# A fused two-layer graph kernel: new order of the prologue, byte checks at the turn, and the place of the last wait for stores

**Trace summary.** How to read it: one execution, slowest core, us unless ns; L and a number is a source line. 1 busy time by engine, 2 the same in 40 slices (tenths; PEclk the granted TensorE clock), 3 DMA queues, 4 the chain that set the end, 5 groups by cost and what they waited for, 6 DMA issues and landing times.

```text
span 1246.9 us, 33861 instructions
## 1 busy us (share of the span) xinstructions
PE 1216.6 (98%) x14866; PEld 968.3 (78%) x14866; DVE 910.2 (73%) x1281; ACT 166.1 (13%) x562; POOL 144.9 (12%) x271
## 2 busy tenths in 40 slices
PE   6899999999999999999999999999999999999997
PEld 5799999989989988888888888888788544444443
DVE  9899998897897788778877787778677554553322
ACT  7580030020021002001100120001100100000000
POOL 3211111111111111111111111100000000000000
PEclk9999999999999999999999999999999999999999
DMA  9999999999999999999999998831110673953402
GB/s 189 119 179 166 177 174 174 177 184 174 166 178 161 148 151 160 148 138 158 140 135 123 149 118 91 77 44 35 36 36 2 207 266 109 367 215 137 168 35 69
DMA packets 105863, 177.06 MB, mean 142 GB/s; under 512 B 8608, under 2 KB 41568, under 8 KB 105712
## 3 DMA queue, kind: packets, MB, share of 16 engines
q0 software_dynamic: 38944, 75.06, 56.0%
q1 hardware_dynamic: 39520, 79.74, 18.7%
q10 hardware_dynamic: 27248, 20.06, 5.3%
HBM read 326.31 MB, written 49.84 MB: 302 GB/s over the span
## 4 chain that ended last, share of the span: by engine, by line
PE 77%; DVE 2%; issue 0%; ACT 0%; DVEq 0%
PE fp_bank L1518 19%; PE fp_bank L1490 15%; PE fp_bank L1461 14%; PE fp_bank L1459 14%; PE fp_bank L1463 14%; DVE fp_seen L1148 1%; PE fp_bank L1508 1%; PE fp_bank L1544 1%; PE fp_bank L1500 0%; DVE fp_both L1128 0%; DVE fp_ef L1423 0%; DVE fp_xin L1175 0%; ACT fp_values L946 0%; DVE fp_ef L1428 0%; DVEq L1147 0%
## 5 line engine op out<-in xcount | busy, mean ns | idle before, releaser
L1128 DVE SCALAR_TENSOR_TENSOR fp_both<-fp_rise,fp_pair,fp_a 128x1024 f32<-128x1024 f32 x511 | 630.6, 1281 | 168.7 <-issue 167.3
L1459 PE MATMUL fp_bank<-fp_ef,fp_both 128*128 128x129 f16 x4096 | 715.2, 219 | 7.7 <-DVE fp_both L1128 4.9
L1461 PE MATMUL fp_bank<-fp_ef,fp_both 128*128 128x129 f16 x4096 | 715.7, 223 | 0.0
L1463 PE MATMUL fp_bank<-fp_ef,fp_both 128*128 128x129 f16 x4096 | 715.1, 218 | 0.0
L1459 PEld LDWEIGHTS fp_bank<-fp_ef,fp_both 128*128 128x128 f16 x4096 | 396.7, 97 | 22.7 <-issue 9.2
L1461 PEld LDWEIGHTS fp_bank<-fp_ef,fp_both 128*128 128x128 f16 x4096 | 399.2, 97 | 13.2
L1463 PEld LDWEIGHTS fp_bank<-fp_ef,fp_both 128*128 128x128 f16 x4096 | 407.9, 100 | 0.0
L1065 POOL DMA_DIRECT2D fp_a<-in_adjG x256 | 136.0, 534 | 679.2 <-DMA fp_a<-in_adjG 370.9
L1490 PE MATMUL fp_bank<-fp_a,fp_values 128*128 128x512 fp8e4 x896 | 211.6, 379 | 0.0
L1518 PE MATMUL fp_bank<-fp_a,fp_values 128*128 128x512 fp8e4 x832 | 183.2, 379 | 0.0
L1518 PEld LDWEIGHTS fp_bank<-fp_a,fp_values 128*128 128x128 f16 x832 | 81.4, 98 | 94.3
(11 more groups left out here) (125 smaller groups left out, 431.0 us busy)
## 6 DMA issues: line engine op xcount, KB each, us to landing
fp_a<-in_adjG POOLq DMA_DIRECT2D x256, 256.0 KB, 36.2
a_scratch<-fp_a SPq DMA_DIRECT2D x144, 256.0 KB, 25.4
fp_a<-a_scratch SPq DMA_DIRECT2D x52, 512.0 KB, 6.1
fp_both<-a_scratch SPq DMA_DIRECT2D x20, 512.0 KB, 7.1
fp_xin<-in_x ACTq DMA_DIRECT2D x8, 512.0 KB, 27.0
x_scratch<-fp_xin ACTq DMA_DIRECT2D x8, 512.0 KB, 26.7
fp_ef<-x_scratch POOLq DMA_DIRECT2D x2, 2048.0 KB, 18.3
out<-fp_ef ACTq DMA_DIRECT2D x16, 256.0 KB, 2.3
```

The source lines that it names most:

```text
L1128: nc.vector.scalar_tensor_tensor(out=both[:, n % MASKS, jj, :, :].rearrange("p w k -> p (w k)").bitcast(F32), in0=rise[:, i % 2, :], scala ...
L1459: nc.tensor.matmul(acc(i, t), hi, ef[:, j, 0, :], start=fresh, stop=False, skip_group_check=True)
L1461: nc.tensor.matmul(acc(i, t), hi, ef[:, j, 1, :], start=False, stop=False, skip_group_check=True)
L1463: last = nc.tensor.matmul(acc(i, t), lo, ef[:, j, 0, :], start=False, stop=False, skip_group_check=True)
```

**Starting point.**

| what | before |
|---|---|
| time, median of 3 | 1249.84 us |
| the profiled execution's own time | 1248.69 us |
| its span | 1246.9 us |
| TensorE (PE) busy | 1216.6 us, 98% |
| VectorE (DVE) busy | 910.2 us, 73% |
| ScalarE (ACT) busy | 166.1 us, 13% |
| GpSimd (POOL) busy | 144.9 us, 12% |
| DMA | 177.06 MB, mean 142 GB/s |
| granted TensorE clock | 0.998 |

**Reference program.**

```python
h = jnp.maximum(_layernorm(x, axis=-1), 0.0)          # x: 8192 x 128 f32, adj: 8192 x 8192 int32 (0 or 1)
# layer 0: graph attention
h1 = h @ a[:128]; h2 = h @ a[128:]
e = leaky_relu(h1 + h2.T, negative_slope=0.01)
attention = softmax(where(adj > 0, e, -9e15), axis=1)
x = x + attention @ h
# layer 1: graph convolution over the kinds of edges
h = jnp.maximum(_layernorm(x, axis=-1), 0.0)
x = x + (adj == 1) @ (h @ w1) + (adj == 2) @ (h @ w2) + (adj == 3) @ (h @ w3) + bias
```

**Patch.**

1. The prologue's chunks are shared out anew: VectorE takes the dots of chunks 3, 6, 9, 12, 14, 15 instead of 3, 5, 7, 9, 12, 15. ScalarE's copies of transposed chunks, which followed the clips by three chunks, stand one or two chunks behind them (`COPY_AFTER`), and all stand ahead of the square root. The last dot comes after the takes of the scores of TensorE's first nine chunks.
2. The chain from scores to masks is another: instead of the maximum of `h2` over all rows (a reduction, a transpose to one row, a reduction on one partition, a matmul that spreads it, a copy) it uses the minimum of `-h2` (a reduction, a transpose of the column broadcast to 128 columns, a reduction on all partitions). One `tensor_scalar` and two exponentials stand in for two and three. The first masks read `rise` from PSUM rather than from ScalarE's copy, and the first unit's second pair of masks is done in halves as well. `value_tails(0)` comes after the first half mask; the extremes of the weights move between other steps. TensorE's filling matmuls (`busy`) go from 3, 1, 6, 2 to 6, 4, 2.
3. At the first turn the four byte checks of the last reading no longer stand ahead of the turn, but one each within the steps of its chunks 1, 3, 5 and 7.
4. ScalarE's wait for all stores moves from the end of the block to behind the branch (inside the branch, GpSimd waits for the stores before the semaphores are cleared).

```diff
-BY_DVE = (3, 5, 7, 9, 12, 15)
+BY_DVE = (3, 6, 9, 12, 14, 15)
-DVE_ORDER = [("stats", 0), ("stats", 1), ("stats", 2), ("stats", 3), ("stats", 4), ("dot", 3), ("stats", 5), ("dot", 5),
-             ("stats", 6), ("dot", 7), ("stats", 7), ("stats", 8), ("dot", 9), ("dot", 12)]
-COPY_LAG = 3
+DVE_ORDER = [("stats", 0), ("stats", 1), ("stats", 2), ("stats", 3), ("stats", 4), ("dot", 3), ("stats", 5), ("stats", 6),
+             ("dot", 6), ("stats", 7), ("dot", 9), ("stats", 8), ("dot", 12), ("dot", 14)]
+COPY_AFTER = {1: 0, 2: 1, 3: 2, 6: 4, 7: 5, 9: 7, 10: 8, 12: 10, 13: 11, 15: 13}
-BUSY = (3, 1, 6, 2)
+BUSY = (6, 4, 2)
...
-                    if k - COPY_LAG in BY_PE:
-                        transfer(k - COPY_LAG)
+                    if k in COPY_AFTER:
+                        transfer(COPY_AFTER[k])
                 act.wait_ge(biased0, 1)
                 nc.scalar.activation(std0[:, :], var0[:, :], ACT.Sqrt).then_inc(rooted0, 1)
-                for k in range(NCH - COPY_LAG, NCH):
-                    if k in BY_PE:
-                        transfer(k)
...
-                nc.scalar.activation(src[:, :], off[:, :], ACT.Exp).then_inc(exped, 1)
-                nc.scalar.activation(grown[:, 1, :], off[:, :], ACT.Exp, scale=SLOPE - 1.0).then_inc(exped, 1)
-                act.wait_ge(bounded, 2)
-                nc.scalar.activation(grown[:, 0, :], srise[:, :], ACT.Exp, scale=1.0 - SLOPE).then_inc(exped, 1)
+                nc.scalar.activation(grown[:, :, :], away0[:, :, :], ACT.Exp, scale=1.0 - SLOPE).then_inc(exped, 1)
+                nc.scalar.activation(src[:, :], away0[:, 1, :], ACT.Exp, scale=-1.0).then_inc(exped, 1)
                 weigh_values(0)
                 for k in range(2):
                     act.wait_ge(risen, k + 1)
+                    act.wait_ge(masks_ready if k else half_ready, 1)
...
-                act.wait_ge(stored, 2 * NCK * 16)
...
-                dot(NCH - 1)
                 dve.wait_ge(rooted0, 1)
                 nc.vector.reciprocal(rstd0[:, :], std0[:, :]).then_inc(inverted0, 1)
                 nc.vector.tensor_copy(h[:, :, D], std0[:, :]).then_inc(columned, 1)
                 dve.wait_ge(scored, NPE - 1)
                 for first, last in PE_RUNS[:-1]:
                     take(first, last)
+                dot(NCH - 1)
                 dve.wait_ge(scored, NPE)
                 take(*PE_RUNS[-1])
...
-                nc.vector.tensor_tensor(hc[:, :, :], raw[:, :, :], rstd0[:, :].unsqueeze(1).to_broadcast([P, 2, NT]),
-                                        ALU.mult).then_inc(ended0, 1)
+                nc.vector.scalar_tensor_tensor(out=nh2, in0=raw[:, 1, :], scalar=-1.0, in1=rstd0[:, :],
+                                               op0=ALU.mult, op1=ALU.mult).then_inc(ended0, 1)
                 dve.wait_ge(ended0, 1)
-                nc.vector.reduce_max(most[:, :], h2c, AX).then_inc(ended0, 1)
+                nc.vector.tensor_reduce(least[:, :], nh2, AX, ALU.min).then_inc(ended0, 1)
+                nc.vector.tensor_tensor(h1c, raw[:, 0, :], rstd0[:, :], ALU.mult).then_inc(ended0, 1)
...
                 dve.wait_ge(crossed, 1)
-                nc.vector.reduce_max(rowmax[:, :], bank[0:1, 6, 0:P], AX).then_inc(ended0, 1)
-                dve.wait_ge(spread, 1)
-                nc.vector.tensor_copy(top0[:, :], bank[:, 7, 0:1]).then_inc(topped0, 1)
+                nc.vector.tensor_reduce(bottom0[:, :], bank[:, 6, 0:P], AX, ALU.min).then_inc(topped0, 1)
...
-                        if half == s and f > 3:
+                        if half == s and f > 3 and not (s == 1 and g == NG - 1):
                             check_again(f)
...
                         if c:
+                            if s and c % 2:
+                                check_again(NG // 2 - 1, c // 2, c // 2 + 1)
                             dve.wait_ge(flipped, m)
...
@@ graph_layers
         with nc.If(refused > 0):
-            clear_semaphores(nc)
+            clear_semaphores(nc, stored)
...
+        nc.scalar.wait_ge(stored, 2 * len(CHUNKS) * 16)
```

More of the change, by code:

```diff
@@ L41 @@
 PARTS = [slice(0, 2), slice(2, 4), slice(4, LC)] + [slice(g * LC, (g + 1) * LC) for g in range(1, NLC)]
-PE_RUNS = [(0, 2), (4, 4), (6, 6), (8, 8), (10, 11), (13, 13), (14, 14)]
+PE_RUNS = [(0, 2), (4, 5), (7, 8), (10, 11), (13, 13)]
 PIECES = [(0, 4), (4, 8)] + [(c * LC, (c + 1) * LC) for c in range(1, NLC)]
-DVE_ORDER = [("stats", 0), ("stats", 1), ("stats", 2), ("stats", 3), ("stats", 4), ("dot", 3), ("stats", 5), ("dot", 5),
-             ("stats", 6), ("dot", 7), ("stats", 7), ("stats", 8), ("dot", 9), ("dot", 12)]
-COPY_LAG = 3
+DVE_ORDER = [("stats", 0), ("stats", 1), ("stats", 2), ("stats", 3), ("stats", 4), ("dot", 3), ("stats", 5), ("stats", 6),
+             ("dot", 6), ("stats", 7), ("dot", 9), ("stats", 8), ("dot", 12), ("dot", 14)]
+COPY_AFTER = {1: 0, 2: 1, 3: 2, 6: 4, 7: 5, 9: 7, 10: 8, 12: 10, 13: 11, 15: 13}
 EPS = 1e-5
@@ L722, in pairs_of, with fast_layers @@
     return factors[:, :].rearrange("p (t k d) -> p t k d", t=NT, k=2)
-def fast_layers(nc, ident, x, adjG, a2, a_rows, w1, bias, a8d, rise_row, part_row, x1, out, bad):
+def fast_layers(nc, ident, x, adjG, a2, a_rows, w1, bias, a8d, rise_row, part_row, x1, out, bad, stored):
     FIN, WEIGH, NCK = 2 * TB, 5, len(CHUNKS)
@@ L758, in fast_layers @@
         hc = ph.sb("hc", [P, 2, NT])
-        h1c, h2c = hc[:, 0, :], hc[:, 1, :]
+        h1c, nh2 = hc[:, 0, :], hc[:, 1, :]
         raw = ph.sb("raw", [P, 2, NT])
-        nh2, srise, off, src, srcs = (ph.sb(n, [P, NT]) for n in ("nh2", "srise", "off", "src", "srcs"))
-        grown, lifted, head = (ph.sb(n, [P, 2, NT]) for n in ("grown", "lifted", "head"))
+        src, srcs = (ph.sb(n, [P, NT]) for n in ("src", "srcs"))
+        away0, grown, lifted, head = (ph.sb(n, [P, 2, NT]) for n in ("away0", "grown", "lifted", "head"))
         pair = ph.sb("pair", [P, 2, NT, 2], F16)
@@ L765, in fast_layers @@
         row = ph.sb("row", [NT, P])
-        aw, ones = ph.sb("aw", [D, 2]), ph.sb("ones", [1, P])
+        aw = ph.sb("aw", [D, 2])
         back, backs = ph.sb("back", [P, NT]), ph.sb("backs", [P, NT, 2], F16)
         mean_col = ph.sb("mean_col", [D, 1])
-        most, top0, width, warm = (ph.sb(n, [P, 1]) for n in ("most", "top0", "width", "warm"))
-        rowmax, steps = ph.sb("rowmax", [1, 1]), ph.sb("steps", [32, 33])
+        least, bottom0, width, warm = (ph.sb(n, [P, 1]) for n in ("least", "bottom0", "width", "warm"))
+        steps = ph.sb("steps", [32, 33])
         total, square, away1 = (ph.sb(n, [P, TB]) for n in ("total", "square", "away1"))
@@ L794, in fast_layers @@
             "counted0", "averaged0", "centred0", "biased0", "rooted0", "inverted0", "columned", "eased")
-        multiplied, dotted, turned0, hT_ready0, scored, taken, wide_one, half_ready, mean_out = named(
-            "multiplied", "dotted", "turned0", "hT_ready0", "scored", "taken", "wide_one", "half_ready", "mean_out")
+        multiplied, dotted, turned0, hT_ready0, scored, taken, half_ready, mean_out = named(
+            "multiplied", "dotted", "turned0", "hT_ready0", "scored", "taken", "half_ready", "mean_out")
         backed, meant, stepped, added, squared, centred = named(
             "backed", "meant", "stepped", "added", "squared", "centred")
-        ended0, crossed, spread, topped0, bounded, exped, paired, risen, rise_out, rowed, rowed_out, warmed = named(
-            "ended0", "crossed", "spread", "topped0", "bounded", "exped", "paired", "risen", "rise_out", "rowed",
+        ended0, crossed, topped0, bounded, exped, paired, risen, rise_out, rowed, rowed_out, warmed = named(
+            "ended0", "crossed", "topped0", "bounded", "exped", "paired", "risen", "rise_out", "rowed",
             "rowed_out", "warmed")
@@ L805, in fast_layers @@
         a8_in, used = slots("a8_in", SLOTS), slots("used", SLOTS)
-        summed_up, moved, flipped, summed, stored, judged, reduced = named(
-            "summed_up", "moved", "flipped", "summed", "stored", "judged", "reduced")
+        summed_up, moved, flipped, summed, judged, reduced = named(
+            "summed_up", "moved", "flipped", "summed", "judged", "reduced")
         x_in, x_out, rise_in, part_kept = named("x_in", "x_out", "rise_in", "part_kept")
@@ L1015, in _ @@
                     act.wait_ge(risen, k + 1)
+                    act.wait_ge(masks_ready if k else half_ready, 1)
+                    act.sem_inc(act_step, 1)
                     nc.scalar.activation(rise[:, 0, k * 512:(k + 1) * 512], bank[:, 4 + k, :], ACT.Copy
@@ L1069, in _ @@
                 pool.dma_start(aw[:, :], a2).then_inc(a_in, 16)
-                nc.gpsimd.memset(ones[:, :], 1.0).then_inc(wide_one, 1)
                 nc.gpsimd.memset(seen[:, :], 0).then_inc(unseen, 1)
@@ L1076, in _ @@
                     load(n)
-                pool.wait_ge(ended, 5)
+                pool.wait_ge(ended, 4)
```

(68 more changed lines are left out.)

**Forecast.** TensorE, 98% busy, was taken to bound the kernel, so only its idle stretches could give time: prologue 2.8 + first turn 2.7 + end 2.1 = 7.6 us, less 0.2, giving 1242.4 us, range 1240.8 to 1245.2.

**After the run.** Run time went down by 0.72%.

The changed kernel takes 1241.28 us (median of six executions, 1240.9 to 1242.08); the kernel before, in the same comparison, 1250.27 us (six, 1249.8 to 1251.58). The ratio is 0.9928, with a 95% interval of 0.9915 to 0.9940: 9.0 us or 0.72% less. The forecast was 1242.4 us, a gain of 7.4 us.

What follows compares the result with a forecast made beforehand.

Steps and rivals of the forecast that it cites:

- The prologue: Stretch before the first mask product: earlier scores and a shorter chain to the masks, 2.8 us saved in all.
- The first step: Prologue: with every copy between the clips, scores finish sooner and their scaling starts at about 36.3 us, 2.0 us earlier.
- The chain: Prologue, scaling to first mask, 5.9 us before: one TensorE pass (about 0.9) and the `rise` copy (0.6) go.
- the 0.4 given back: Prologue: the values' tails now stand behind the first half mask, which costs 0.4 us of the chain's saving.
- VectorE limits the first units: Start of the main part: VectorE bounds the first units too, so the prologue counts 2.8 us in all.
- The first turn: TensorE's wait for the first scaled chunk goes whole, 2.7 us, as four 1.25 us checks move into 2.5 us pauses.
- The end: Behind the last store: barrier, register load and branch run beside the store's landing, 2.1 us saved.
- The 0.2 us taken off: Deduction of 0.2 us from the summed gain, for copies that wait for TensorE.
- The feared stall of ScalarE: Prologue: copies one chunk behind stall ScalarE's clips; prologue ends 5 us later, only the turn gains, 1252.1 us.

**Why the prediction was right, and where a term of it was off.**

**The main cause.** The kernel takes 9.0 us less (1250.27 to 1241.28) because TensorE, busy 98% of the time with nearly the same work, stands idle less in the prologue and at the first turn, and because less follows its last instruction. Timed with one part taken back at a time, on a chip where the whole change brought 9.2 us (1250.44 to 1241.24): the old prologue costs 3.6 us (1244.83 us), the stores' wait back in the block 1.4 (1242.66), the four byte checks back ahead of the first turn 5.1 (1246.32). These make 10.1; each ratio has an interval of about 0.13% (1.6 us) either way, so they agree with 9.2. Two further sets with the checks put back, on other chips, took 4.7 and 5.0 us less than the kernel before, where the whole change brings 9.0 to 9.2; that puts the checks at 4.0 to 4.5. Read the other way, the kernel with the old prologue and the two other parts is 5.6 us faster than the kernel before; less the 1.4 of the end, 4.2 are left for the turn.

**The prologue** was forecast at 2.8 us: scores scaled 2.0 us earlier, 1.1 from a shorter chain to the first product (0.9 and 0.6 saved up to the first mask, 0.4 given back), and a little lost to VectorE, which paces the first units. The first step held: the scaling came 1.8 us earlier (36.50 for 38.33). The chain was sized too small: from the scaling to the first mask it took 3.75 us instead of 5.88, so 2.1 saved where 1.5 were forecast, with the 0.4 given back as forecast. The first product came 3.6 us earlier, of which 2.8 were left at the second unit and at the last projection. That this equals the forecast is luck of the pair of traces: over three traces with the old prologue and seven with the new one the first product comes 4.2 us earlier and VectorE's last work of the first layer starts 3.4 us earlier (1008.30 for 1011.67, medians), and timed the prologue is worth 3.6. That VectorE limits the first units is borne out: TensorE waits 2.46 us for the second unit's masks, where it had 1.22 and 0.27 before. Around the end of this wait the granted clock falls to 0.50 for 3.4 us in five of the seven traces, which leaves no mark on the time: with it VectorE's last work of the first layer starts at 1007.90 to 1008.49 us, without it at 1008.25 and 1008.34.

**The first turn** was forecast at 2.7 us, the wait that TensorE had for the first scaled chunk while VectorE still did four checks of 1.25 us. The mechanism is right: the wait is gone, it returns as 2.7 us in all three traces of the kernel with the checks put back, and the readings behind the turn give nothing back (207.5 us from the first transposes at the turn to the last of the kernel before, 207.4 in the changed one). This term was too small against the 4.0 to 5.1 us timed. A part of what it left out is that the clock can fall behind such a pause. In one of those three traces the granted clock falls from 2.4 to 1.2 GHz behind the pause, eight matmuls take 2.79 us instead of 1.89, and 1.7 us are lost beyond the pause; the execution took 1246.37 us. With eleven matmuls that add nothing put into the pause, all five executions took 1243.55 to 1244.42 us, while without them 8 of 14, on three chips, took over 1245.4; on the one chip that ran both it was 2 of 5, so this agrees with the cause without proving it. The filled kernel is 0.23% (2.9 us) over the changed one by its ratio to the kernel before (0.9952 against 0.9929), about the bare pause. For the kernel before itself a fall at the turn is argued, not shown: its two traces, of 1248.69 and 1249.54 us, have the pause without the fall, and are shorter than its medians of 1249.8 to 1250.4. Its timed executions point the same way, though: of 23, the five with the lowest mean granted clock (0.996) took 1250.36 to 1252.03 us, median 1251.4, the eight at 0.997 have a median of 1250.3, and the ten with the highest (0.998) took 1249.31 to 1250.73, median 1249.9.

The Trainium skill ("TensorE: Matmul & The Clock Gate", Part 1) has it that a throttled array is the default and activity releases it, and that the chip's count of activity runs freely rather than from the kernel's start, so that runs of one kernel differ. By that rule one and the same pause can cost clock in some executions and none in others; the traces agree, with 1.00 four times (twice in the kernel before, twice with the checks put back) and 0.50 once behind the same 2.7 us.

**The end** was forecast at 2.1 us and brought 1.4, in the trace and timed. The step that failed is that barrier, register load and branch would all run beside the last store at no cost: the barrier did, and the register load of the branch's flag started 0.9 us behind the flag's write instead of 2.9. But the load now took 0.93 us instead of 0.48, beside the store still in flight. Of the 2.0 us by which it starts earlier, 0.45 went there and some 0.2 into what follows, whose causes no run here separates.

The misses have opposite signs: +1.3 to +2.4 us at the turn, +0.6 to +0.8 in the prologue and -0.7 at the end, which lead from 7.4 to 9.0; that the sum came so close is in part luck. The 0.2 us taken off for ScalarE's copies that wait for TensorE have one row, a wait of 0.18 us at 23.6 us, and ScalarE waits longer for VectorE after it (0.23 and 0.67), so it doesn't reach the end of the prologue. The feared stall of ScalarE, whose copies now stand one or two chunks behind its clips, didn't come: the scores end 3.3 us earlier.

What stays open: the traces add up to 3.4 + 2.9 + 1.4 = 7.7 us where 9.0 to 9.2 are timed, and that the rest is clock lost at the turn in most executions of the kernel before is not traced. With the checks put back, executions go up to 1247.16 us, 3.2 over the shortest, where the traced fall of the clock explains 1.7 and the scatter of the prologue 0.6; no trace of so long an execution was had.

**What to carry to other kernels.**

Where a saturated TensorE waits once for VectorE, look at what VectorE does just ahead that nobody awaits, and put it into the pauses behind. Price such a wait at its length plus a chance of half clock behind it (here one trace in five, 1.7 us), and time it over several executions, since one trace shows only one of the two cases. The same fall costs nothing where TensorE waits for another engine anyway, as in the first units here. A wait for stores belongs behind whatever the kernel still does at its end, here 1.4 us. A first product that comes earlier is worth only what the engine that feeds it can follow with.

**What the runs showed of the hardware.**

- After one pause of 2.7 us in a fully busy stretch the granted clock stayed at 1.00 in four traces and fell to 0.50 for 3.4 us in a fifth, which cost 1.7 us; the fall began 1.3 us after the work had resumed.
- Around the end of a wait of 2.46 us at the start of the main part it fell to 0.50 for 3.4 us in five of seven traces, at no cost that could be measured, since VectorE paced that stretch.
- Loading one word from SBUF into an engine's registers took 0.48 us with no DMA under way (475 to 478 ns on the sync and scalar queues, three traces) and 0.90 to 0.95 us on the same queues while a 256 KB store was in flight (seven traces). The Trainium skill ("DMA: Bandwidth & Descriptors", section "Latency and other measured facts") puts the floor of such a load at about 600 ns; the load measured here at 0.48 us lies below it, and the measurement decides.
- The prologue's length scatters: the first product came at 45.06, 45.63 and 46.23 us in three traces with the same prologue.
